# A recurrent cell's gate products with 32 moving columns in place of 64 in the first half of the time loop

## The chip, the cores and the metric

The kernel runs on one core of a Trainium2 chip. The metric is the device time of one execution in microseconds. The kernel before was timed three times: 880.72 us median, 880.04 lowest, 881.01 highest. A further execution was taken by the hardware profiler; all rows below are of that one.

## The reference

The input x has 4 sequences of 256 tokens with 256 features. Four things are computed in a row:

```python
# 1. GRU over time (256 steps), h of shape [4, 256]
r = sigmoid(i_r + h_r); z = sigmoid(i_z + h_z)      # h_* = h @ W_hh + b_hh, i_* = x_t @ W_ih + b_ih
n = tanh(i_n + r * h_n)
h = (1 - z) * n + z * h
# 2. differential attention on the GRU's outputs: rope, causal softmax twice, 16 heads
attn = rms_norm(attn1 - lam * attn2, ln_w, ln_b) * (1 - LAMBDA_INIT) @ Wo;  x = x + attn
# 3. block attention over 8 blocks, projection, layer norm with gamma and beta
# 4. x + mixture of 8 experts, ternary weights, 8-bit activations, one expert for each token
```

Step t of the GRU needs the state of step t-1, so its 256 steps can't run side by side.

## The kernel before

The 256 GRU steps are a loop of 32 iterations of U = 8 steps (`schedule`). The attention is a pipeline that runs in the same loop, behind the steps: iteration i projects the eight states of iteration i-1 (`project`, 36 products), and its eight units (4 sequences x 2 halves of the heads) are spread over the slots of the eight steps: `score` (float32 products of the query and the keys, then a mask), `turn` and `mix` (float32 products with the softmax weights and the values). Up to iteration 16 (HALF) there are at most 128 keys and L is P = 128; from iteration 17 on L is T = 256. One expert matrix is quantised in each of most iterations (ScalarE, VectorE, four transposes).

The order of the work on each engine is the order of the code; there is no scheduler. Engines wait for each other by semaphores. In one step s TensorE issues, in this order:

- `step` (lines 1237 to 1279): the products of the state `hp` with the recurrent weights `whp`, for the gates reset (`bank_R`, line 1266), update (`bank_Z`, line 1248, in `side`) and candidate (`bank_N`, line 1276). The state is held as two float16 parts, and so are the weights, so each gate needs several products. In the first half the reset gate takes 16 products, eight with the high part of the state (they wait for `hi_new`), then eight with the low part (they wait for `h_rdy`); update and candidate take eight each.
- `reset_in`: the input's share of the next step's reset gate, which must wait until ScalarE has read `bank_R` (`r_act`).
- the expert's products, and in the step s = 0 the projection.
- `score`, `turn` and `mix` of the units that are due in this slot.
- `update_in` and `candidate_in`, the input's share of the other two gates of the next step.

The state has only 4 sequences, so a reset product has 4 useful columns for each half of the output. The kernel writes the same result several times: `copies` gives a view of the bank in which the result stands every 32 columns, and the moving operand is broadcast. `wide` is the number of moving columns with the copies; only the first copy is read by anyone. It is 64 as long as L < T and 32 afterwards.

VectorE's part of a step is a chain of scans and small operations: `zsum` (waits for `bank_Z`), `nsum` (waits for `bank_N` and for ScalarE's tanh of the reset gate, `d0n`), `om`, `d0h`, `AT`, then the new state in two parts, `hp` (high, `hi_new`) and, after `h`, the low part (line 888, `h_rdy`), and then the attention's `rl`, `nmx` and `Cm`. ScalarE computes the three tanh of a step, the softmax exponentials, and copies `As`; in some steps it also has a long operation of the expert's matrix. From iteration 17, s = 1, on, the reset gate uses eight products as the update gate does (`side_by_side`) and VectorE has one scan more (`rsum`).

In iteration 17, step s = 0, `step` is still in the first half's form of sixteen reset products but with `wide` = 32. Iterations 0 and 1 have no attention or its beginning only; in iteration 0 the input's share of the gates for the second half of the time axis is still being computed (`input_gates`).

Of the kernel before, what the change touches and what calls it, by code (L numbers as in the profile page):

```python
# [14 lines left out]
B, T, D = 4, 256, 256  # L15
# [57 lines left out]
def adaln_attn_ffn(nc, x, cond, W_ih, W_hh, b_ih, b_hh, Wq, Wk, Wv, Wo, lq1, lk1, lq2, lk2, ln_w, ln_b,  # L73
                   rms_w, Wk2, Wo2, gamma, beta, router, wg, wu, wd, consts, out):
    with ExitStack() as ctx:
# [279 lines left out]
        def counter(i):  # L355

            known = {}

            def value(k):
                if k not in known:  # L360
                    known[k] = i * U + k
                return known[k]
            return value
# [5 lines left out]
        def side_by_side(s, L, Lp):  # L369

            return L == T and not (Lp == P and s == 0)
# [775 lines left out]
        def _(pe):  # L1147
# [212 lines left out]
            def iteration(i, recurrence, L, Lp, w):  # L1360
                v = counter(i)
                for s in range(U):
                    if recurrence:
                        step(v, s, 32 if L == T else 64, side_by_side(s, L, Lp))
                        if L < T:
                            reset_in(v, s + 1, L == T, side_by_side(s, L, Lp))
                    if isinstance(i, int) and i == 0:
# [35 lines left out]
            update_in(counter(0), 0)  # L1403
            candidate_in(counter(0), 0)
            schedule(pe, iteration)


# [152 lines left out]
```

## Time and profile before

| | |
|---|---|
| median of 3 runs | 880.72 us |
| lowest, highest | 880.04, 881.01 us |
| the profiled execution: time | 878.14 us |
| its span | 876.1 us |
| mean granted clock of TensorE | 0.953 of 2.4 GHz |
| TensorE products busy | 788.2 us, 90% |
| VectorE busy | 686.1 us, 78% |
| ScalarE busy | 462.8 us, 53% |
| GpSimd busy | 277.0 us, 32% |

Matmuls are pipelined: the busy time of one is longer than the distance from its start to the start of the next. So the cost of a group of products is read from the start of the group to the start of the next group, and not from the durations. In the timeline one row is a run of equal instructions; the number behind the start is the time from the start of the first to the end of the last. What stands in brackets is the time for which the engine sat idle before, and what it waited for. A float32 product is recorded as two instructions.

### The profile page before, as it was taken

How to read it: one execution, taken by the hardware profiler on the slowest of the kernel's cores; microseconds unless marked ns; L12 is line 12 of the kernel's file. 1: busy time of each engine (PE TensorE's matmuls, PEld its weight loads, DVE VectorE, ACT ScalarE, POOL GpSimd, SP SyncE). 2: the span in 40 equal slices, each digit the busy share in tenths (PEclk: the TensorE clock that was granted, in tenths of full speed). 3: DMA queues.
4: the chain of work that ended last, by engine and by line, in shares of the span. 5: the costliest groups of instructions: out<-in, count | busy, mean ns of one | idle time of the engine just before them, and what ended most of it. 6: DMA issues, size and time to landing. Idle time of an engine off the chain costs nothing.

```text
span 876.1 us, 38036 instructions
## 1 busy us (share of the span) xinstructions
PE 788.2 (90%) x12926; PEld 691.0 (79%) x12926; DVE 686.1 (78%) x3700; ACT 462.8 (53%) x1792; POOL 277.0 (32%) x692
## 2 busy tenths in 40 slices
PE   4387999999999999999999999999999999546986
PEld 2156899999999999999888888888888888335444
DVE  3856788888888887888888888888888886846695
ACT  2544466666656665665555666666555555404421
POOL 2330333333333333333333333333333333003440
PEclk9788999999999999999999999999999999675799
DMA  7100000000000000000000000000000000000000
GB/s 244 27 1 2 3 13 12 12 12 23 13 12 12 12 12 12 12 12 13 3 15 12 12 12 12 12 12 12 2 1 0 0 0 1 1 0 1 1 18 31
DMA packets 13185, 13.54 MB, mean 15 GB/s; under 512 B 2300, under 2 KB 12376, under 8 KB 13144
## 3 DMA queue, kind: packets, MB, share of 16 engines
q1 hardware_dynamic: 13144, 13.01, 4.7%
q8 instruction: 23, 0.38, 0.2%
q14 instruction: 18, 0.15, 0.1%
HBM read 11.96 MB, written 1.05 MB: 15 GB/s over the span
## 4 chain that ended last, share of the span: by engine, by line
PE 60%; DVE 23%; ACT 7%; issue 6%; DMA 1%; SPq 1%; DVEq 1%; POOL 0%; ACTq 0%; POOLq 0%
PE bank_R L1266 10%; PE bank_A L1315 6%; PE bank_Z L1248 6%; PE bank_M L1302 4%; PE bank_P L1289 4%; PE bank_O L1327 4%; PE bank_S L1302 4%; PE bank_N L1276 4%; PE bank_R L1248 3%; PE bank_A L1318 2%; DVE nsum L860 2%; DVE hp L860 2%; DVE d0h L876 2%; ACT d0n L593 2%; PE bank_O L1326 2%
## 5 line engine op out<-in xcount | busy, mean ns | idle before, releaser
L500 POOL TENSOR_TENSOR qb<-qT,cf 128x128 f32<-128x128 f32 x256 | 119.4, 473 | 142.8 <-DVE hp L888 107.4
L1315 PE MATMUL bank_A<-Cm,pr 128*128 128x64 f32 x768 | 128.3, 276 | 0.3 <-ACT As L614 0.3
L1266 PE MATMUL bank_R<-hp,whp 128*128 128x64 f16 x2192 | 120.0, 203 | 5.5 <-DVE hp L860 5.0
L1315 PEld LDWEIGHTS bank_A<-Cm,pr 128*128 128x128 f32 x768 | 105.8, 191 | 17.8 <-DVE Cm L927 2.4
L1248 PE MATMUL bank_Z<-hp,whp 128*128 128x64 f16 (+1 forms) x2048 | 112.0, 201 | 0.0
L614 ACT COPY As<-bank_A 128x192 f32<-128x192 f32 (+1 forms) x256 | 87.4, 342 | 37.5 <-PE bank_A L1318 37.1
L1266 PEld LDWEIGHTS bank_R<-hp,whp 128*128 128x128 f16 x2192 | 96.4, 98 | 13.3 <-DVE hp L860 7.4
L1327 PE MATMUL bank_O<-As 128*128 128x64 f32 x512 | 92.4, 262 | 0.4 <-DVE om L932 0.2
L1276 PE MATMUL bank_N<-hp,whp 128*128 128x16 f16 x2048 | 91.6, 174 | 0.0
L860 DVE TENSOR_TENSOR_SCAN nsum<-d0n,bank_N 128x48 f32<-128x48 f32 x256 | 64.6, 252 | 30.6 <-ACT d0n L593 29.5
L1248 PEld LDWEIGHTS bank_Z<-hp,whp 128*128 128x128 f16 x2048 | 87.0, 101 | 0.0
L860 DVE TENSOR_TENSOR_SCAN zsum<-d0z,bank_Z 128x24 f32<-128x24 f32 x256 | 49.2, 192 | 43.5 <-PE bank_Z L1248 43.4
L598 ACT ACTIVATE tz<-zsum 128x8 f32<-128x8 f32 x256 | 52.9, 207 | 56.7 <-DVE zsum L860 55.6
L1327 PEld LDWEIGHTS bank_O<-As 128*128 128x128 f32 x512 | 78.3, 193 | 0.9 <-issue 0.9
L600 ACT ACTIVATE d1h<-nsum 128x8 f32<-128x8 f32 x256 | 55.7, 217 | 37.4 <-DVE nsum L860 33.1
L1276 PEld LDWEIGHTS bank_N<-hp,whp 128*128 128x128 f16 x2048 | 74.2, 98 | 0.0
L1302 PE MATMUL bank_S<-ar_k,qb 128*128 128x128 f32 (+1 forms) x256 | 73.4, 368 | 0.0
L927 DVE TENSOR_TENSOR Cm<-selL,rl 128x64 f32<-128x64 f32 x256 | 72.9, 285 | 0.0
L1302 PE MATMUL bank_M<-ar_k,qb 128*128 128x128 f32 (+1 forms) x256 | 72.5, 365 | 0.0
L593 ACT ACTIVATE d0n<-rsum 128x8 f32<-128x8 f32 x119 | 25.7, 216 | 87.1 <-DVE rsum L860 87.1
L1318 PE MATMUL bank_A<-cf,ar_v 128*128 128x128 f32 x256 | 71.5, 279 | 0.0
L473 POOL TENSOR_TENSOR rp<-qkv,cf 128x128 f32<-128x128 f32 x32 | 14.0, 438 | 181.8 <-DVE rot L907 181.8
(348 smaller groups left out, 2188.3 us busy)
## 6 DMA issues: line engine op xcount, KB each, us to landing
ar_att<-in_L_ffn_wg SPq DMA_DIRECT2D x8, 256.0 KB, 2.7
ar_att<-in_L_ffn_wu SPq DMA_DIRECT2D x8, 256.0 KB, 2.6
ar_att<-in_L_ffn_wd SPq DMA_DIRECT2D x8, 256.0 KB, 2.5
xtb<-in_x SPq DMA_DIRECT2D x4, 256.0 KB, 5.2
out<-ar_v SPq DMA_DIRECT2D x32, 32.0 KB, 1.8
ar_whh<-in_L_cond_W_hh SPq DMA_DIRECT2D x1, 768.0 KB, 4.4
ar_wih<-in_L_cond_W_ih SPq DMA_DIRECT2D x1, 768.0 KB, 6.7
cf<-in_consts SPq DMA_DIRECT2D x1, 571.0 KB, 5.2
```

The lines of the kernel that those rows point to most:

```text
L500: g.tensor_tensor(qb[:, n % 4], qT[:, h, :, b].unsqueeze(1).broadcast_to([P, SM, U]), C["qmask"].unsqueeze(2).broadcast_to([P, SM, U]), AL ...
L600: a.activation(d1h[:, :, 0], nsum[:, :, 5], ACT.Tanh, scale=inv).then_inc(n_act, 1)
L614: a.copy(As[:, p, 0:w], bA[:, 0:w]).then_inc(at_cp, 1)
L860: scan = lambda o, d0, d1: nc.vector.tensor_tensor_scan(flat(o), flat(d0), d1, 0.0, ALU.mult, ALU.add)
L927: TT(Cm[:, p], selL[:], rl[:, p:p + 1].broadcast_to([P, 64]), ALU.mult).then_inc(c_rdy, 1)
L1248: last = mm(to[:, :, :, 0:2], w(g, m, k, wp), h[:, k, :, 1:3].unsqueeze(1).broadcast_to([P, wide // 8, B, 2]), start=False, stop=(k == KC ...
L1266: last = mm(copies(bR, wide // B)[:, :, o:o + B], w(0, m, k, wp), h[:, k, :, part].unsqueeze(1).broadcast_to([P, wide // B, B]), start=Fal ...
L1276: last = mm(bN[:, o:o + 24].rearrange("p (b d c) -> p b d c", d=2, c=3)[:, :, :, 0:2], w(2, m, k, wp), h[:, k, :, 1:3].unsqueeze(2).broadc ...
L1302: mm(bank[:, 0:L], qb[:, n % 4].rearrange("p h q -> p (h q)"), kT[:, h, b, 0:L], start=True, stop=False, skip_group_check=True)
L1315: mm(bA[:, c * 64:(c + 1) * 64], pr[:, n % 2, c * P:(c + 1) * P], Cm[:, n % 2], start=True, stop=True)
L1318: nc.tensor.transpose(bA[:, o:o + P], vT[:, h, b, L - P:L], ident).then_inc(at_mm, 1)
L1327: mm(bO[:, 0:64], As[:, n % 2, w:w + P], As[:, n % 2, w - 64:w], start=(L == P), stop=True).then_inc(o_mm, 1)
```

## The change

One argument of `step` in TensorE's program: in the first half too, the number of moving columns is 32.

```diff
@@ iteration(i, recurrence, L, Lp, w), TensorE
                 for s in range(U):
                     if recurrence:
-                        step(v, s, 32 if L == T else 64, side_by_side(s, L, Lp))
+                        step(v, s, 32, side_by_side(s, L, Lp))
                         if L < T:
                             reset_in(v, s + 1, L == T, side_by_side(s, L, Lp))
```

With it the reset products write 8 copies in place of 16 and the update products 4 in place of 8; the candidate products have no such argument. The number of instructions, their order, their waits and the first copy's place are as before. TensorE's program at one step of the first half, where `128x16x4` and `128x8x4x2` are the 64 columns and `128x8x4` and `128x4x4x2` the 32:

```order
 L1225 MATMUL bank_N<-btab,SI 128x8x3
 L1226 MATMUL bank_N<-gblk,SI 128x8x3
-L1266 MATMUL bank_R<-hp,whp 128x16x4 x16
-L1248 MATMUL bank_Z<-hp,whp 128x8x4x2 x8
+L1266 MATMUL bank_R<-hp,whp 128x8x4 x16
+L1248 MATMUL bank_Z<-hp,whp 128x4x4x2 x8
 L1276 MATMUL bank_N<-hp,whp 128x8x2 x8
 L1215 MATMUL bank_R<-gblk,SI 128x8 x3
```

Nothing moved; the two groups have other widths.

## Rows read from the trace of the kernel before

**Rows 1.** The page: busy time and instructions of each engine; TensorE's granted clock in 40 slices.

```profile
PE 788.2 (90%) x12926; PEld 691.0 (79%) x12926; DVE 686.1 (78%) x3700; ACT 462.8 (53%) x1792; POOL 277.0 (32%) x692
...
PEclk9788999999999999999999999999999999675799
```

**Rows 2.** Waits between 100 and 400 us: who waited for whom, us in total, times, longest.

```profile
DVE zsum L860 <- PE bank_Z L1248: 35.7, 87, 1.1
```

**Rows 3.** Timeline of TensorE: start, us, line, operation; 64-column gate products.

```profile
259.07 0.82 PE L1266 MATMUL bank_R<-hp,whp 128*128 128x64 f16 x16
259.73 0.50 PE L1248 MATMUL bank_Z<-hp,whp 128*128 128x64 f16 x8
260.06 0.37 PE L1276 MATMUL bank_N<-hp,whp 128*128 128x16 f16 x8
...
261.31 0.92 PE L1266 MATMUL bank_R<-hp,whp 128*128 128x64 f16 x16
...
265.15 1.21 PE L1289 MATMUL bank_P<-hist,wqp 128*128 128x64 f16 x36
266.20 0.47 PE L1302 MATMUL bank_S<-ar_k,qb 128*128 128x128 f32 x2
```

**Rows 4.** Timeline of TensorE: the first step of iteration 17, 32 columns.

```profile
407.73 0.57 PE L1266 MATMUL bank_R<-hp,whp 128*128 128x32 f16 x16
408.13 0.36 PE L1248 MATMUL bank_Z<-hp,whp 128*128 128x32 f16 x8
408.34 0.35 PE L1276 MATMUL bank_N<-hp,whp 128*128 128x16 f16 x8
```

**Rows 5.** Timeline of VectorE: the zsum scans of eight steps, idle time before each in brackets.

```profile
252.57 0.20 DVE L860 TENSOR_TENSOR_SCAN zsum<-d0z,bank_Z 128x24 f32<-128x24 f32 x1 [0.19 <-PE bank_Z L1248]
...
255.02 0.20 DVE L860 TENSOR_TENSOR_SCAN zsum<-d0z,bank_Z 128x24 f32<-128x24 f32 x1 [0.43 <-PE bank_Z L1248]
...
257.71 0.20 DVE L860 TENSOR_TENSOR_SCAN zsum<-d0z,bank_Z 128x24 f32<-128x24 f32 x1 [0.34 <-PE bank_Z L1248]
...
260.27 0.20 DVE L860 TENSOR_TENSOR_SCAN zsum<-d0z,bank_Z 128x24 f32<-128x24 f32 x1 [0.22 <-PE bank_Z L1248]
...
262.61 0.20 DVE L860 TENSOR_TENSOR_SCAN zsum<-d0z,bank_Z 128x24 f32<-128x24 f32 x1 [0.15 <-PE bank_Z L1248]
...
265.07 0.20 DVE L860 TENSOR_TENSOR_SCAN zsum<-d0z,bank_Z 128x24 f32<-128x24 f32 x1
...
268.34 0.20 DVE L860 TENSOR_TENSOR_SCAN zsum<-d0z,bank_Z 128x24 f32<-128x24 f32 x1 [1.07 <-PE bank_Z L1248]
```

**Rows 6.** Timeline of ScalarE: the reset gate's tanh of step 5.

```profile
257.71 0.16 ACT L596 ACTIVATE d0n<-bank_R 128x8 f32<-128x8 f32 x1
```

**Rows 7.** Timeline of TensorE in iterations 0, 1 and 2.

```profile
60.09 0.22 PE L1215 MATMUL bank_R<-gblk,SI 128*128 128x8 bf16 x3 [1.33 <-ACT d0n L596]
...
99.34 0.82 PE L1266 MATMUL bank_R<-hp,whp 128*128 128x64 f16 x16
```

**Rows 8.** Windows: busy time (x instructions) of PE, PEld, DVE, ACT, POOL; then the granted clock.

```profile
75.00:83.00 8.00, 6.58 (x111) 5.99 (x110) 6.83 (x34) 2.70 (x10) 0.72 (x2) 0.57 0.01 2
83.00:91.00 8.00, 6.78 (x149) 5.79 (x147) 4.69 (x29) 1.84 (x9) 1.97 (x7) 1.00 0.01 3
...
97.00:250.00 153.00, 151.27 (x3075) 146.37 (x3072) 123.67 (x770) 93.43 (x401) 52.27 (x145) 1.00 0.04 12
...
408.00:417.00 9.00, 8.34 (x182) 7.61 (x179) 7.92 (x52) 4.46 (x25) 2.42 (x7) 1.00 0.01 4
```

**Rows 9.** Timeline of TensorE at the lower clock: 64-column gate products, and float32 products.

```profile
76.47 1.03 PE L1266 MATMUL bank_R<-hp,whp 128*128 128x64 f16 x16 [0.68 <-DVE hp L860]
77.33 0.81 PE L1248 MATMUL bank_Z<-hp,whp 128*128 128x64 f16 x8
...
795.43 0.67 PE L1449 MATMUL bank_R<-cf,ar_k 128*128 128x128 f32 x2
795.89 0.86 PE L1455 MATMUL bank_M<-rT,ar_gates 128*128 128x8 f32 x4
```

## The prediction

> **What bounds the kernel now.** I read the page first. TensorE is busy for 90% of the span, VectorE for 78%, and TensorE's granted clock is full, 2.4 GHz, in all slices from the fifth to the thirty-third [rows 1]. Then the windows by stage: between 97 and 250 us TensorE is busy for 151.3 of 153 us, VectorE for 123.7, and the clock is 1.00 [rows 8]. So in the first half TensorE's queue is nearly always full. That does not make it the only bound. The recurrence closes through VectorE, which does its own attention work between the new state and the next `zsum`. What tells the two apart is the wait before `zsum`: where VectorE sat idle for the update gate's products, TensorE was late; where it did not, VectorE was. Between 100 and 400 us these waits are 35.7 us in 87 waits, the longest 1.1 us [rows 2]. The eight steps of one iteration show how they lie: 0.19, 0.43, 0.34, 0.22, 0.15, none, 1.07, and none in the eighth, whose row repeats the sixth's form [rows 5]. The long one follows the projection.
>
> The iterations 2 to 16 run from the first reset product at 99.34 us [rows 7] to the one at 407.73 us [rows 4]: 308.4 us for 15, 20.6 us each.
>
> **What the change removes, in TensorE's time.** At 64 columns the sixteen reset products take 259.73 - 259.07 = 0.66 us and the eight update products 260.06 - 259.73 = 0.33 us, 41 ns each [rows 3]. The trace before holds the changed form once, in the first step of iteration 17: 408.13 - 407.73 = 0.40 us for the same sixteen and 408.34 - 408.13 = 0.21 us for the eight, 25 ns each [rows 4]. So each step gives up 0.26 + 0.12 = 0.38 us of TensorE's time. There are 17 iterations of 8 such steps, 136. If TensorE were the bound in all, this would be 136 x 0.38 = 52 us. This is the upper end.
>
> The Trainium skill's page "TensorE: Matmul & The Clock Gate", section "Back-to-back issue gap", has the distance of two products as the columns divided by 2.4 GHz and 2.5 ns more, and for small ones a floor near 25 ns. For 64 columns this is 29 ns, and the projection's 36 products of 64 columns take 266.20 - 265.15 = 1.05 us, 29 ns each [rows 3]: there the trace agrees. For the gate products at 64 columns it does not, they take 41 ns. By the rule the change would be worth only 24 x 4 ns = 0.10 us in a step, an estimate of 13 us in all. I go by the rows, as both widths of the very same products stand in the trace.
>
> **What of it reaches the end.** TensorE's 0.38 us shorten the way from the state to `zsum`, and a step becomes shorter by that until VectorE is the later one. So step by step the gain is the smaller of 0.38 and the wait that stood there [rows 5]:
>
> - the step with 0.19 gives 0.19, the one with 0.43 gives 0.38, those with 0.22 and 0.15 give these;
> - the one with 0.34 gives only 0.04: the next scan, `nsum`, also needs the reset gate's tanh, which ended at 257.71 + 0.16 = 257.87 us because ScalarE had the expert's long operation before it, while `zsum` ended at 257.91 [rows 5, 6];
> - the two without a wait give nothing by themselves. But TensorE's lead grows over the one before the projection too, and the long wait of 1.07 has room for two steps' worth, 0.76.
>
> The sum is 0.19 + 0.38 + 0.04 + 0.22 + 0.15 + 0.76 = 1.74 us an iteration, of 20.6. For 15 iterations: 26 us.
>
> Iteration 0 gives almost nothing in its first six steps: TensorE sits idle for 1.33 us until ScalarE, which is converting the input's gates, has done the reset gate's tanh [rows 7]. Its last two steps and iteration 1 hang on the recurrence alone, TensorE being busy for only 6.8 of 8 us [rows 8]. There the eight late reset products and the update products are on the path: 0.13 + 0.12 = 0.25 us a step at least and 0.38 at most. For ten steps I take 3 us.
>
> Other edits there are none. The copies that fall away are read by nobody, no wait is added, and no queue gets another order. In total 29 us.
>
> **The sum.** The profiled execution took 878.1 us, 2.6 us less than the median of the runs. 878.1 - 29 = 849, and with the 2.6 us back, 852 us for the median. This case's own range is 845 to 862: the lower end if VectorE's own work, which partly waits for TensorE too, moves up with it; the upper if the waits under 0.25 us don't turn into time.
>
> **Rivals.**
>
> *The clock falls (slower).* The 32 copied columns less are work that TensorE no longer does, and the clock is granted by what it does. The clock was at its lower level, 1.2 GHz, around 76 to 82 us (0.57 in the window) after a stretch in which TensorE mostly waited [rows 8]. For it: in the changed kernel TensorE will have gaps in every step, as VectorE becomes the bound. Against it: between 83 and 91 us TensorE has the gate products alone, with gaps, and the clock is 1.00; between 408 and 417 us the kernel already runs 32 columns, with even fewer reset products and mostly 128 keys, and the clock is 1.00 too [rows 8]. Both stretches are short, and the first has 64 columns, so neither excludes it. Price: at the lower clock the gate products at 64 columns take (77.33 - 76.47)/16 = 54 ns in place of 41, and two float32 products of 128 columns take 795.89 - 795.43 = 0.46 us [rows 9]. From the candidate's start to the next reset product there are 261.31 - 260.06 = 1.25 us, of which some 1.0 is attention [rows 3]; doubled, with gate products of 32 columns near their old time, a step is about 3.1 us in place of 2.6. With the projection's double time this is 5 us an iteration more than before, 75 us over fifteen. The gain at the full clock is 26. So it decides from about a quarter of the time on: a quarter at the lower clock gives about 880 us, one half about 905, all of it about 955. Only in iterations 0 and 1 it would cost 1 to 3 us.
>
> The same page of the Trainium skill, section "Part 1: The HAM clock gate", speaks against this change: it has the lower clock as the default state, and activity as what releases it. Whether the rest suffices here only the changed kernel's rows can show; by that rule alone I could not choose between 852 and 905.
>
> *VectorE and ScalarE take back the small gains.* Only the waits of 1.07 and 0.43 turn into time, 0.76 + 0.38 = 1.14 us an iteration, 17 us, and with 2 us from iteration 1 the time is 862, range 860 to 868. For it: VectorE is busy for 81% of the time already, and in two of eight steps it never waits [rows 5, 8]. Against it: the waits are named and of one kind.
>
> *More than forecast.* Where TensorE comes earlier, the scores and the turned values come earlier, and VectorE's and ScalarE's idle time elsewhere shrinks too. If every wait for the update gate went, 35.7 us in 300, it would be 2.4 us an iteration, 37 us with 3 for the start: 841 us. The bound of 52 us gives 829.
>
> *Nothing.* The 25 ns of the one step are a chance of its neighbours, or VectorE is the bound already: 880 us.
>
> **How the numbers follow.** Forecast 0.57, clock 0.24, small gains taken back 0.11, more than forecast 0.05, nothing 0.03. The clock case is slower in 0.21 and a draw or faster in 0.03 (few lapses). A change within 0.2%, 1.8 us, can't be told from none. Faster: 0.57 + 0.11 + 0.05 + 0.02 = 0.75; same 0.04; slower 0.21. The range goes from 843 (of the larger gain most is left out, 0.04) to 892, which leaves out the clock case with more than about a third of the time low, 0.14.
>
> **What would show it.** Right: the clock 1.00 in all slices of the first half; reset and update products 25 ns apart; an iteration of 18.8 us and iteration 17 reached near 379 us; the waits of `zsum` for the update products nearly gone, and TensorE waiting for `hp` or the low part of the state instead. The last 470 us, from iteration 17 on, unchanged. Wrong: the clock at its lower level within iterations 2 to 16, with the steps of 3 us; or the waits of `zsum` gone and the step still 2.5 us, which would mean that the attention's chain over ScalarE is what I left out.

## The result: 12.5 us faster, not 29

| | before | after |
|---|---|---|
| median of 4 runs | 880.87 us | 868.33 us |
| lowest, highest | 880.04, 886.33 us | 867.45, 869.62 us |
| the profiled execution: time, span | 878.1, 876.1 us | 869.6, 867.6 us |
| mean granted clock | 0.953 | 0.923 |

The ratio is 0.9856, 95% interval 0.9829 to 0.9883. The direction was forecast, the size was not: 12.5 us in place of 29. 868 us lies within the range that was given and outside the likeliest case's own, 845 to 862.

The two profiled executions lie on opposite sides of their medians, 2.7 us below for the kernel before and 1.3 above for the changed one. So the profiles are 8.5 us apart where the medians are 12.5 apart, and 4 us of the shortfall that the tables of profiles show below belong to these two executions alone.

The page of the changed kernel, to be read beside [rows 1]:

```profile
PE 766.4 (88%) x12926; PEld 660.3 (76%) x12926; DVE 683.6 (79%) x3700; ACT 461.1 (53%) x1792; POOL 278.2 (32%) x692
...
PEclk9765699989989999999999999999999999765799
```

The instructions are the same in number. TensorE is busy for 22 us less. The row of the clock has two things that [rows 1] has not: the low slices at the start go deeper and one slice further (97656 in place of 97889), and two slices in the first half, the ninth and the twelfth, are at 8.

**The products.** One step of the changed kernel, the timeline of TensorE:

```profile
184.45 0.56 PE L1266 MATMUL bank_R<-hp,whp 128*128 128x32 f16 x16
184.85 0.36 PE L1248 MATMUL bank_Z<-hp,whp 128*128 128x32 f16 x8
185.06 0.35 PE L1276 MATMUL bank_N<-hp,whp 128*128 128x16 f16 x8
```

0.40 us for the sixteen and 0.21 us for the eight, 25 and 26 ns each, as [rows 4] had it.

**The waits.** The changed kernel between 100 and 390 us; columns as in [rows 2]:

```profile
DVE zsum L860 <- PE bank_Z L1248: 14.7, 23, 1.0
PE bank_R L1266 <- DVE hp L888: 5.8, 29, 0.2
DVE nsum L860 <- ACT d0n L596: 4.9, 14, 0.4
```

VectorE waited for the update gate 87 times, 35.7 us; now it does 23 times, 14.7 us. Fifteen of these are the long wait behind the projection, together 9.4 us: it fell from 1.07 to about 0.63 us. Most of the rest stands in the iterations at the lower clock. TensorE now waits for the low part of the state. Both were forecast. The third row is not in the waits of before: `nsum` now waits for ScalarE in fourteen of the iterations, 0.35 us each time.

**The time by stage.** The marks are the starts of the projections in the two profiled executions, that is the first product of line 1289 in iterations 2 and 17:

| | before | after | change |
|---|---|---|---|
| start to iteration 2's projection | 100.6 us | 106.8 us | +6.2 |
| iterations 2 to 16 (to iteration 17's projection) | 307.9 | 292.1 | -15.9 |
| the rest of the span | 467.6 | 468.7 | +1.2 |
| span | 876.1 | 867.6 | -8.5 |

The rest was between 467.4 and 469.0 us in all kernels that compute the reference's result, so its 1.2 us are within its scatter. Of the 6.2 us at the start, 1.7 stand ahead of the first product with the recurrent weights, where the two kernels are the same:

```profile
43.69 1.01 PE L1266 MATMUL bank_R<-hp,whp 128*128 128x64 f16 x16
```
```profile
45.38 0.59 PE L1266 MATMUL bank_R<-hp,whp 128*128 128x32 f16 x16
```

The first is of the kernel before, the second of the changed one. In the other twelve kernels of this document this product starts at 45.6 to 46.4 us, so the profiled execution of before was early. The change accounts for the other 4.5 us.

An iteration of before takes 20.55 us. Of after, most take 19.15 us, and three take 21.05, 21.11 and 19.98. Three of the changed kernel's iterations in the view of windows (busy time as in [rows 8], then the granted clock):

```profile
88.30:106.82 18.52, 17.18 (x360) 15.59 (x361) 12.93 (x74) 6.53 (x32) 6.42 (x18) 0.63 0.01 4
145.20:164.33 19.13, 18.10 (x414) 17.22 (x413) 16.55 (x105) 12.47 (x54) 7.22 (x21) 1.00 0.04 14
164.33:185.38 21.05, 20.07 (x414) 19.25 (x413) 16.59 (x106) 12.47 (x54) 7.34 (x21) 0.84 0.04 12
```

The first is iteration 1, the other two are neighbours that do the same work (414 products each), and the one whose mean clock is 0.84 takes 1.9 us longer. The three long iterations together cost 62.14 - 3 x 19.15 = 4.7 us; I call them lapses.

So there are three differences from the forecast: the start lost 4.5 us (6.2 in these two profiles) where 3 were to be won; a clean iteration gives 1.40 us, where 1.74 was forecast; and the lapses cost 4.7 us.

### The profile page after: what moved, and what is told of

Read it like the earlier page. It is cut to its first block, busy times and chain, and to the rows that moved or that the text cites. A ratio compares the mean times of both kernels' runs of the same rounds, so it can differ in the third digit from the quotient of the medians.

```text
span 867.6 us, 38036 instructions
## 1 busy us (share of the span) xinstructions
PE 766.4 (88%) x12926; PEld 660.3 (76%) x12926; DVE 683.6 (79%) x3700; ACT 461.1 (53%) x1792; POOL 278.2 (32%) x692
## 4 chain that ended last, share of the span: by engine, by line
PE 47%; DVE 30%; ACT 10%; issue 8%; DMA 1%; SPq 1%; DVEq 1%; POOL 0%; ACTq 0%; POOLq 0%
PE bank_A L1315 5%; PE bank_P L1289 4%; PE bank_S L1302 4%; PE bank_R L1266 4%; PE bank_M L1302 3%; DVE nsum L860 3%; PE bank_Z L1248 3%; PE bank_N L1276 3%; DVE hp L860 3%; PE bank_O L1327 3%; PE bank_R L1248 3%; DVE d0h L876 2%; DVE h L860 2%; DVE hp L888 2%; PE bank_A L1318 2%
## 5 line engine op out<-in xcount | busy, mean ns | idle before, releaser
L1315 PEld LDWEIGHTS bank_A<-Cm,pr 128*128 128x128 f32 x768 | 107.7, 194 | 18.3 <-DVE Cm L927 2.4
L1266 PE MATMUL bank_R<-hp,whp 128*128 128x32 f16 x2192 | 87.2, 183 | 7.8 <-DVE hp L888 6.0
L1248 PE MATMUL bank_Z<-hp,whp 128*128 128x32 f16 x2048 | 93.7, 185 | 0.0
L1276 PE MATMUL bank_N<-hp,whp 128*128 128x16 f16 x2048 | 89.6, 174 | 0.0
L1266 PEld LDWEIGHTS bank_R<-hp,whp 128*128 128x128 f16 x2192 | 70.1, 97 | 13.1 <-DVE hp L888 9.4
L1248 PEld LDWEIGHTS bank_Z<-hp,whp 128*128 128x128 f16 x2048 | 71.1, 97 | 0.0
L888 DVE TENSOR_TENSOR hp<-h,hp 128x8 f16<-128x8 f32 x256 | 47.4, 185 | 29.6 <-DVE h L860 0.2
L927 DVE TENSOR_TENSOR Cm<-selL,rl 128x64 f32<-128x64 f32 x256 | 70.7, 276 | 0.0
L1276 PEld LDWEIGHTS bank_N<-hp,whp 128*128 128x128 f16 x2048 | 70.0, 96 | 0.0
L940 DVE TENSOR_REDUCE AT<-om 128x8 f32<-128x64 f32 x256 | 68.6, 268 | 1.2
```

The lines of the kernel that those rows point to most:

```text
L927: TT(Cm[:, p], selL[:], rl[:, p:p + 1].broadcast_to([P, 64]), ALU.mult).then_inc(c_rdy, 1)
L940: nc.vector.tensor_reduce(AT[:, h].rearrange("p (q b) -> p q b", b=B)[:, :, b], om[:, n % 2].rearrange("p h q -> p q h"), AX_X, ALU.add).t ...
L1248: last = mm(to[:, :, :, 0:2], w(g, m, k, wp), h[:, k, :, 1:3].unsqueeze(1).broadcast_to([P, wide // 8, B, 2]), start=False, stop=(k == KC ...
L1266: last = mm(copies(bR, wide // B)[:, :, o:o + B], w(0, m, k, wp), h[:, k, :, part].unsqueeze(1).broadcast_to([P, wide // B, B]), start=Fal ...
L1276: last = mm(bN[:, o:o + 24].rearrange("p (b d c) -> p b d c", d=2, c=3)[:, :, :, 0:2], w(2, m, k, wp), h[:, k, :, 1:3].unsqueeze(2).broadc ...
L1315: mm(bA[:, c * 64:(c + 1) * 64], pr[:, n % 2, c * P:(c + 1) * P], Cm[:, n % 2], start=True, stop=True)
```

## The experiments

Each kernel was timed beside the kernel before on the same chip; the ratios are to that. "Clean" is the usual length of one of iterations 2 to 16 in the profiled execution (those from 3 to 15 at the full clock nearly all agree within 0.1 us), "lapses" the number of these iterations in which the mean clock was below 0.95, "start" where iteration 2's projection begins, "clock 57-90" the granted clock from 57 to 90 us. These columns are of one profiled execution of each kernel.

| kernel | median, us | ratio, 95% | start | clock 57-90 | clean | lapses |
|---|---|---|---|---|---|---|
| before | 880.8, 881.2, 880.1 | 1 | 100.6 | 0.90 | 20.55 | 0 |
| changed | 868.3 | 0.9856 (0.9829-0.9883) | 106.8 | 0.56 | 19.15 | 3 |
| wide_in_0_1 | 866.0 | 0.9829 (0.9806-0.9852) | 103.3 | 0.90 | 19.15 | 3 |
| narrow_in_0_1 | 885.0 | 1.0054 (1.0034-1.0074) | 104.9 | 0.69 | 20.55 | 0 |
| cols_48 | 866.1 | 0.9824 (0.9800-0.9847) | 102.5 | 0.84 | 19.50 | 0 |
| reset_32_update_64 | 866.8 | 0.9829 (0.9807-0.9851) | 107.8 | 0.71 | 19.37 | 0 |
| reset_64_update_32 | 876.5 | 0.9941 (0.9919-0.9964) | 105.1 | 0.79 | 20.13 | 0 |
| small_refill | 863.0, one run | - | 106.8 | 0.60 | 19.00 | 3 |
| refill_at_6 | 859.3 | 0.9771 (0.9749-0.9793) | 105.3 | 0.71 | 18.88 | 1 |
| step_4_alone | 857.3 | 0.9739 (0.9721-0.9757) | 106.7 | 0.72 | 18.86 | 0 |
| wide_in_0_1_and_step_4 | 856.4 | 0.9720 (0.9695-0.9746) | 104.1 | 0.90 | 18.87 | 0 |
| wide_01_s4_refill_6 | 857.0 | 0.9730 (0.9709-0.9750) | 103.8 | 0.90 | 18.87 | 0 |
| wide_in_0_1_and_step_6 | 869.3 | 0.9867 (0.9832-0.9901) | 103.7 | 0.90 | 19.41 | 4 |
| wide_01_s4_48 | 862.9 | 0.9809 (0.9782-0.9836) | 102.3 | 0.90 | 19.15 | 3 |

### The start: 64 columns back in iterations 0 and 1, and 32 there alone

```diff
# wide_in_0_1
-                        step(v, s, 32, side_by_side(s, L, Lp))
+                        step(v, s, 64 if isinstance(i, int) and i < 2 else 32, side_by_side(s, L, Lp))
# narrow_in_0_1, against the kernel before
-                        step(v, s, 32 if L == T else 64, side_by_side(s, L, Lp))
+                        step(v, s, 32 if L == T or (isinstance(i, int) and i < 2) else 64, side_by_side(s, L, Lp))
```

> 64 columns in iterations 0 and 1, 32 in iterations 2 to 16. Theory (the change gains in iterations 2 to 16 and loses at the start, where the clock falls to 1.2 GHz): the projection of iteration 1 starts near 81.5 us as in the kernel before, not at 88.3 as in the changed one, and iterations 2 to 16 take some 292 us as in the changed kernel; with the 0.6 us that iteration 1 gained given back, and 7 us of the start regained, the time is about 862 us, 6 below the changed kernel and 18 to 19 below the one before. Rival (the late start is an accident of the profiled execution, or comes from elsewhere): about 868 us.

> 32 columns in iterations 0 and 1 alone, 64 in iterations 2 to 16: the other part of the change. Theory: this part alone makes the kernel slower, by 5 to 7 us, to 886 to 888 us, with a granted clock of 0.5 in most of 57 to 90 us. Rival (gate products of half the width only help there, as predicted, 3 us): 878 us.

With 32 columns in iterations 0 and 1 alone the kernel is slower than before, 1.0054 (1.0034 to 1.0074), 4.8 us by that ratio, and iteration 2 starts 4.3 us later. A loss of 5 to 7 us was expected. With 64 there and 32 elsewhere it is at 866.0 us, between the 862 that were expected and the rival's 868; iteration 2 starts 3.5 us earlier than in the changed kernel, and the medians are 2.3 us apart with intervals that overlap. With step 4 left at 64 columns as well (below), the same edit of the start is worth 0.8 us (856.4 against 857.3), which is no difference. So the start's part is a loss in the kernel in which it stands alone, and its size is uncertain.

The profiles tell it better if they are counted from the first product with the recurrent weights. From there to iteration 2's projection it takes 56.3 to 57.7 us in the six kernels with 64 columns in iterations 0 and 1, and 58.8 to 61.4 in the four with 32. The loss is 1 to 5 us. The windows of the start, in the order before, changed, narrow_in_0_1, wide_in_0_1:

```profile
57.00:90.00 33.00, 25.42 (x404) 19.91 (x402) 21.97 (x91) 15.66 (x37) 2.21 (x7) 0.90 0.01 2
```
```profile
57.00:90.00 33.00, 24.39 (x287) 15.45 (x286) 18.54 (x70) 14.14 (x30) 1.15 (x3) 0.56 0.01 1
```
```profile
57.00:90.00 33.00, 24.19 (x334) 16.50 (x334) 20.25 (x77) 14.83 (x35) 1.18 (x3) 0.69 0.01 2
```
```profile
57.00:90.00 33.00, 25.34 (x372) 19.30 (x372) 21.97 (x84) 15.79 (x38) 1.16 (x3) 0.90 0.01 2
```

TensorE did 404 products in these 33 us before and 287 after, at a granted clock of 0.90 and of 0.56. The second and the third kernel have the same program in iterations 0 and 1 and differ by 0.13, so with 32 columns the clock varies from one execution to the next. How this takes time shows the timeline of TensorE in iteration 0, first of the changed kernel, then of the kernel before:

```profile
61.89 0.22 PE L1215 MATMUL bank_R<-gblk,SI 128*128 128x8 bf16 x3 [1.69 <-ACT d0n L596]
61.97 3.76 PE L1167 MATMUL bank_A<-ar_x,ar_wih 128*128 128x512 f32 x4
65.52 0.23 PE L1219 MATMUL bank_Z<-gblk,SI 128*128 128x24 bf16 x1
65.60 0.19 PE L1225 MATMUL bank_N<-btab,SI 128*128 128x24 bf16 x1
```
```profile
60.16 1.96 PE L1167 MATMUL bank_A<-ar_x,ar_wih 128*128 128x512 f32 x4
61.96 0.18 PE L1219 MATMUL bank_Z<-gblk,SI 128*128 128x24 bf16 x1
```

The same four products of the input's gates take 61.96 - 60.16 = 1.80 us before and 65.52 - 61.97 = 3.55 us after. The state's next products stand behind them in TensorE's queue, so each such step costs 1.75 us more. In both kernels TensorE idles for over a microsecond in each step here, for ScalarE; only with 32 columns does the clock not hold. The new state of step 6, first before, then changed:

```profile
75.98 0.43 DVE L860 TENSOR_TENSOR_SCAN hp<-d0h,d1h 128x24 f16<-128x24 f32 x1
```
```profile
82.92 0.21 DVE L860 TENSOR_TENSOR_SCAN hp<-d0h,d1h 128x24 f16<-128x24 f32 x1
```

From the first product with the recurrent weights to there it takes 32.3 us before and 37.5 after: all of the loss, 5.2 us, lies in the first seven steps, beside the input's gates. From there to iteration 2's projection the changed kernel is the faster one, 23.9 against 24.6 us, though its clock in iteration 1 is 0.63 against 0.96.

The Trainium skill's page "TensorE: Matmul & The Clock Gate", section "Part 1: The HAM clock gate", has the lower clock as the default and activity as what releases it. The windows agree with it: with the same instructions but for their columns the clock is 0.90 in all six kernels with 64 columns in iterations 0 and 1, and 0.56 to 0.71 in the four with 32.

### The middle: 48 columns, and one gate at a time

```diff
# cols_48, against the kernel before
-                        step(v, s, 32 if L == T else 64, side_by_side(s, L, Lp))
+                        step(v, s, 32 if L == T else 48, side_by_side(s, L, Lp))
# reset_32_update_64: 32 columns for the reset gate, 64 for the update gate (the new last argument of `step`)
+                        step(v, s, 32, side_by_side(s, L, Lp), 32 if L == T else 64)
# reset_64_update_32
+                        step(v, s, 32 if L == T else 64, side_by_side(s, L, Lp), 32)
```

> 48 columns in the whole first half, the step between. The clock theory has two terms that move against each other: TensorE's time for a gate product lies between 25 and 41 ns, about 30 to 33 ns, which still lets most of the 1.4 us an iteration through (VectorE and ScalarE were later anyway), and the clock in iteration 0 is kept more often than with 32 and the three lapses after it are fewer. Expected 860 to 866 us. Rival (columns do nothing for the clock, only the products' time counts): halfway in time, 874 us, and the clock as in the changed kernel.

> 32 columns in the reset products alone of the first half, 64 in the update products: one term of the sum, 16 x 16 ns = 0.26 us of TensorE's time a step. By the prediction's rule (the smaller of the wait before zsum and what TensorE saves): 0.19 + 0.26 + 0.04 + 0.22 + 0.15 + 0.52 = 1.38 us an iteration, 19.2 us; with more columns than in the changed kernel the lapses should be fewer. 862 to 866 us. Rival (the products' cost is not additive; the first eight reset products are hidden by the wait for the state's low part): 0.13 + 0 a step, an iteration near 19.9 us, 871 us.

> The other term: 32 columns in the update products alone, 0.12 us of TensorE's time a step. By the rule: 0.12 + 0.12 + 0.04 + 0.12 + 0.12 + 0.24 = 0.76 us an iteration, 19.8 us, no lapses, 869 to 871 us. Rival: as long as TensorE is the bound in most steps, the whole 0.12 x 8 = 0.96, 19.6 us, 866 us.

At 48 columns a step's products stand in the timeline of TensorE so:

```profile
265.08 0.69 PE L1266 MATMUL bank_R<-hp,whp 128*128 128x48 f16 x16
265.61 0.42 PE L1248 MATMUL bank_Z<-hp,whp 128*128 128x48 f16 x8
265.86 0.36 PE L1276 MATMUL bank_N<-hp,whp 128*128 128x16 f16 x8
```

0.53/16 = 33 ns and 0.25/8 = 31 ns. The clean iteration is 19.50 us, 0.35 longer than with 32, there is no lapse, and the start is at 0.84: 866.1 us, at the edge of what was expected (860 to 866) and not to be told from the changed kernel.

The Trainium skill's page "TensorE: Matmul & The Clock Gate", section "Back-to-back issue gap", makes the distance the columns divided by 2.4 GHz and 2.5 ns more, and about 25 ns for small ones. An estimate from it is 29, 23 to 25 and 25 ns for 64, 48 and 32. For the gate products the runs show 41, 31 to 33 and 25: it agrees at 32 and is short above.

The reset gate alone gives 1.18 us in a clean iteration (20.55 - 19.37), the update gate alone 0.42 us. Neither has a lapse. The rule of the sum had given 1.38 and 0.76, so both fell short, and the second missed its expected time by far (876.5 us in place of 869 to 871). Most of both shortfalls is one step: in step 4, from one `hp` scan to the next, before takes 2.57 us and each of the three kernels with a part of the change, or both, takes 2.83, where the rule had 0.04 less than before. With 0.30 us taken off for it, the rule gives 1.08 and 0.46, to be compared with the measured 1.18 and 0.42.

Together the parts are 1.60 us, and the change of both gives 1.40. Step 4 does not explain this, as its loss counts twice in the 1.60 and once in the 1.40. It fits the rule's other half: where one part has used up a wait, the other finds none (1.38 and 0.76 are 2.14, for both the rule has 1.74). What holds step 4 the next experiments show.

### The fourth step: a VectorE scan behind GpSimd's product

In the changed kernel, seven of eight steps are within 0.2 us of the length that before's step less its share of the forecast's sum [rows 5] gives; step 4 (from one `hp` scan to the next) takes 236.95 - 234.12 = 2.83 us where 2.53 was expected and before had 2.57. Rows of the timeline of the changed kernel, GpSimd, VectorE and ScalarE, in order of time:

```profile
233.92 0.43 POOL L458 COPY gblk<-ar_gates 128x288 bf16 x1
...
234.12 0.29 DVE L860 TENSOR_TENSOR_SCAN hp<-d0h,d1h 128x24 f16<-128x24 f32 x1
...
234.31 0.47 POOL L500 TENSOR_TENSOR qb<-qT,cf 128x128 f32<-128x128 f32 x1
234.34 0.50 DVE L860 TENSOR_TENSOR_SCAN h<-d0h,d1h 128x24 f32<-128x24 f32 x1
...
235.38 0.81 ACT L621 ACTIVATE ar_att<-ar_att,wlim,wsi 128x512 f32<-128x512 f32 x1 [0.52 <-DVE wsi L951]
...
236.10 0.16 ACT L596 ACTIVATE d0n<-bank_R 128x8 f32<-128x8 f32 x1
...
236.36 0.26 DVE L860 TENSOR_TENSOR_SCAN nsum<-d0n,bank_N 128x48 f32<-128x48 f32 x1 [0.35 <-ACT d0n L596]
```

To be read backwards: `nsum` waits 0.35 us for the reset gate's tanh; this stood behind the expert's operation of 0.81 us on ScalarE; that waited 0.52 us for VectorE's `wsi`, which is queued behind the scan `h`; and `h` takes 0.50 us where it usually takes 0.18. It ends at 234.84, 0.06 after GpSimd's product ends. Two edits test this chain. One puts 64 columns back in step 4 alone (later products, so a later state); the other leaves 32 columns in all steps and moves GpSimd's copy of the gates (`refill`) from slot 3 to slot 6, which changes when GpSimd's products run. A third makes the copy a third as large; it leaves out the shares of the update and candidate gates, so its states are wrong, and only its times in step 4 are used here. Its 863.0 us are one profiled execution and not compared with the medians.

```diff
# step_4_alone; wide_in_0_1_and_step_4 adds "or (isinstance(i, int) and i < 2)"
+                        step(v, s, 64 if L == P and s == 4 else 32, side_by_side(s, L, Lp))
# refill_at_6, to the changed kernel
-                    if s == 3 and recurrence:
+                    if s == (6 if L == P else 3) and recurrence:
                         refill(i, v, 0, ga_used, ga_rdy)
# small_refill, to the changed kernel: only the reset gate's share is copied
+                        pool.wait_ge(ga_used, v(8))
+                        g.tensor_copy(gblk[:, 0:4, 0], gtab[:, bass.ds(i * U + U, 4), 0]).then_inc(ga_rdy, U)
```

> As the first of these, and 64 columns also in step s = 4 of each iteration of the first half, the step before the longest pause of TensorE (it waits for ScalarE's tanh behind the expert's long operation), at which each lapse of the clock began in the changed kernel. Theory: the lapses (three, together about 4.7 us) go, and the wider products cost nothing or next to it, since ScalarE is the later one in this step: 858 us, the clock 1.00 from iteration 2 to 16, and every iteration 19.1 to 19.3 us. Rival (the lapses start whenever the load of several steps is low, not at that pause): as the first of these, 862, or 1 to 2 us more for the wider products.

> 64 columns in step 4 of iterations 0 to 16 and 32 elsewhere, iterations 0 and 1 included. Tells how the gain of 12 us of the run with both parts over the changed kernel is shared. Theory: the start costs 4 us, as measured alone (885.0 against 880.8), and the rest, 8 us, is the iteration of 18.87 in place of 19.15 (4.2 us) and the lapses that are gone (4 to 5 us): 860 us, no lapse from iteration 2 on. Rival (the start decides where the lapses come): lapses again, 864 or more.

> The changed kernel (32 columns in the whole first half) with GpSimd's first refill moved from slot 3 to slot 6 in iterations 1 to 16. In slot 3 it stands ahead of the queries that TensorE's score now waits for (0.2 us once an iteration) and next to the slow scans of step 4. Theory (in step 4 GpSimd's queue has come onto the path, by its lateness and by the slow scans beside it): the queries come 0.4 us earlier, step 4 lasts 2.5 to 2.6 us in place of 2.83, the iteration falls from 19.15 to 18.85 to 19.0, 864 to 866 us with the start and the lapses as they are. Rival (only the ScalarE operation behind step 4 counts): 19.15 and 868.

> The changed kernel with GpSimd's first refill of the input gates cut to a third: only the reset gate's share of steps 0 to 3 is copied, those of the update and candidate gates keep the first block's values. In the changed kernel the scan h of step 4 takes 0.50 us in place of 0.18 while that copy runs, the expert's long operation on ScalarE starts later by it, and the step lasts 2.83 us in place of the predicted 2.53. If VectorE and GpSimd are in each other's way there, the scan falls back to about 0.2 and the iteration from 19.15 to 18.8 to 18.9 us, and the lapses, which began in the pause of that step, change with it. Rival (the scan is slow for another reason, ScalarE or a wait inside it): nothing changes, 19.15.

Timelines of the same place, first wide_in_0_1_and_step_4:

```profile
228.04 0.22 DVE L860 TENSOR_TENSOR_SCAN hp<-d0h,d1h 128x24 f16<-128x24 f32 x1
...
228.16 0.50 POOL L500 TENSOR_TENSOR qb<-qT,cf 128x128 f32<-128x128 f32 x1
228.18 0.17 DVE L860 TENSOR_TENSOR_SCAN h<-d0h,d1h 128x24 f32<-128x24 f32 x1
...
228.93 0.82 ACT L621 ACTIVATE ar_att<-ar_att,wlim,wsi 128x512 f32<-128x512 f32 x1 [0.23 <-DVE wsi L951]
...
229.91 0.25 DVE L860 TENSOR_TENSOR_SCAN nsum<-d0n,bank_N 128x48 f32<-128x48 f32 x1 [0.35 <-ACT d0n L596]
```

Then refill_at_6:

```profile
228.10 1.30 POOL L500 TENSOR_TENSOR qb<-qT,cf 128x128 f32<-128x128 f32 x3 [0.24 <-POOL qT L486]
...
229.11 0.35 DVE L860 TENSOR_TENSOR_SCAN hp<-d0h,d1h 128x24 f16<-128x24 f32 x1
...
229.39 0.18 DVE L860 TENSOR_TENSOR_SCAN h<-d0h,d1h 128x24 f32<-128x24 f32 x1
...
230.11 0.81 ACT L621 ACTIVATE ar_att<-ar_att,wlim,wsi 128x512 f32<-128x512 f32 x1 [0.26 <-DVE wsi L951]
...
231.09 0.25 DVE L860 TENSOR_TENSOR_SCAN nsum<-d0n,bank_N 128x48 f32<-128x48 f32 x1 [0.35 <-ACT d0n L596]
```

Then small_refill:

```profile
233.19 0.21 DVE L861 TENSOR_TENSOR_SCAN hp<-d0h,d1h 128x24 f16<-128x24 f32 x1
233.22 0.47 POOL L500 TENSOR_TENSOR qb<-qT,cf 128x128 f32<-128x128 f32 x1
...
233.31 0.45 DVE L861 TENSOR_TENSOR_SCAN h<-d0h,d1h 128x24 f32<-128x24 f32 x1
```

The distances in step 4, from the start of `hp`, in us (the remaining starts of before and small_refill were read from the same view):

| kernel | to the expert's operation | from there to `nsum` | to `nsum` | clean iteration |
|---|---|---|---|---|
| before | 1.00 | 0.98 | 1.98 | 20.55 |
| changed | 1.26 | 0.98 | 2.24 | 19.15 |
| small_refill | 1.12 | 0.98 | 2.10 | 19.00 |
| refill_at_6 | 1.00 | 0.98 | 1.98 | 18.88 |
| wide_in_0_1_and_step_4 | 0.89 | 0.98 | 1.87 | 18.87 |

From the expert's operation on it is 0.98 us in all five, so what the scans lose in front of it is lost to the step. Against the changed kernel the step is 0.14, 0.26 and 0.37 us shorter and the clean iteration 0.15, 0.27 and 0.28. (In the last, the 64 columns cost 0.08 us of it again in the step ahead of step 4's `hp`, 2.48 in place of 2.40 us.)

So the chain holds, and one reading of it fell: it is not the copy that slows `h`. In small_refill the copy is done before `h` starts, and `h` still takes 0.45 us, beside the product `qb`. What the copy holds is `hp`: 0.29 us in the changed kernel, ending at 234.41, 0.06 after the copy, and 0.21 in small_refill. In all of the rows above in which a scan is slow it ends 0.06 or 0.07 us after GpSimd's operation (`h`: 234.84 and 234.78; `hp`: 229.46 and 229.40; `h`: 233.76 and 233.69), whatever its own start. It is held until GpSimd is through, and not slowed in proportion.

Such meetings are not new with the change. In the kernel before, in the same step, it is `hp` that meets the product, and `h` comes behind it and takes 0.17 us:

```profile
255.82 0.46 POOL L500 TENSOR_TENSOR qb<-qT,cf 128x128 f32<-128x128 f32 x1
...
255.99 0.36 DVE L860 TENSOR_TENSOR_SCAN hp<-d0h,d1h 128x24 f16<-128x24 f32 x1
```

The two scans take 0.36 + 0.17 = 0.53 us there and 0.29 + 0.50 = 0.79 in the changed kernel. The 0.26 between them is what step 4 loses. In the fourteen kernels 312 of the scans `hp` and `h` of iterations 2 to 16 take more than 0.24 us, and each of them ends 0.06 or 0.07 us after an operation of GpSimd that had begun before it. In wide_in_0_1_and_step_4 the two records start 0.02 us apart as well, yet `h` takes 0.17 us and GpSimd's product 0.50 us, where it took 0.46 to 0.47 in the other kernels: there VectorE seems to have come first. Starts that near together can't be put in order from the records, so this half is read from the durations.

One kernel shows both outcomes in neighbouring iterations. These are steps 4 of iterations 10 and 11 of reset_32_update_64, then the windows of the two iterations:

```profile
273.81 0.47 POOL L500 TENSOR_TENSOR qb<-qT,cf 128x128 f32<-128x128 f32 x1
273.83 0.51 DVE L860 TENSOR_TENSOR_SCAN h<-d0h,d1h 128x24 f32<-128x24 f32 x1
...
293.17 1.07 POOL L500 TENSOR_TENSOR qb<-qT,cf 128x128 f32<-128x128 f32 x2
293.19 0.18 DVE L860 TENSOR_TENSOR_SCAN h<-d0h,d1h 128x24 f32<-128x24 f32 x1
```
```profile
263.01:282.39 19.38, 18.62 (x418) 17.92 (x415) 16.64 (x105) 12.45 (x54) 7.24 (x21) 1.00 0.05 14
282.39:301.47 19.08, 18.57 (x417) 17.92 (x414) 16.35 (x105) 12.44 (x54) 7.24 (x21) 1.00 0.04 14
```

With the same program and the full clock, the one iteration of fifteen in which `h` is not held is 0.30 us shorter than its neighbour (there the first of GpSimd's two products takes 0.50 us). In wide_in_0_1_and_step_6, `h` is free in two iterations, and they take 19.15 and 19.14 us in place of 19.41. So the held scan is the cause of the lost time, apart from anything else that the edits do.

The Trainium skill's page "SBUF — State Buffer", section "SBUF: two separate sides", has a pair of ports that VectorE and GpSimd share as a lock: with two inputs in SBUF, as the scan `h` has, VectorE's instruction and one of GpSimd that reads SBUF exclude each other, and whoever comes first keeps it for the whole instruction. The ends just quoted agree with it, and so do the durations of GpSimd's product where `h` was not held.

The mean of the `h` scans between 110 and 380 us is 0.216 to 0.224 us in each of the eight kernels in which step 4 of iterations 2 to 16 has 32 or 48 columns for at least one gate and the copy stays in slot 3; it is 0.181 or 0.182 us in the four with 64 columns in step 4 or the copy in slot 6, and 0.194 and 0.195 in the two that have 64 columns in all steps of these iterations, where the `h` of step 3 is the held one (0.29 us) and not that of step 4. So each half of the change by itself makes `h` of step 4 meet the product.

Two of the expectations were too high: refill_at_6 was to be at 864 to 866 us and is at 859.3 (its profile has one lapse in place of three), and step_4_alone was to be at 860 and is at 857.3. For wide_in_0_1_and_step_4 858 were expected (856.4), but with iterations of 19.1 to 19.3 us and not 18.87.

### Is it step 4, or any 64 columns?

```diff
# wide_in_0_1_and_step_6
+                        step(v, s, 64 if (isinstance(i, int) and i < 2) or (L == P and s == 6) else 32, side_by_side(s, L, Lp))
# wide_01_s4_48
+                        step(v, s, 64 if isinstance(i, int) and i < 2 else 48 if L == P and s == 4 else 32, side_by_side(s, L, Lp))
```

> 64 columns in iterations 0 and 1 and in step s = 6 of the others, in place of s = 4. Two readings of the run with step 4 (856.4 us) are told apart. Reading A: the lapses of the clock begin at the pause behind step 4, and the wider products help because they stand there; then with step 6 the lapses come as with 32 everywhere (two or three, 1 to 2 us each) and the time is 865 to 867 us, with an iteration of 19.1 to 19.3. Reading B: any more columns in the iteration keep the clock; then there are no lapses, and the time is 861 to 863. In both, the iteration of 18.87 us is not reached, since it came from step 4's scans no longer colliding with GpSimd's copy; if it is reached, that reading is wrong.

> 64 columns in iterations 0 and 1, 48 in step 4 and 32 in the other steps. Between the run with 64 in step 4 (856.4, no lapse, 18.87 us) and that with 32 there (866.0, lapses, 19.15 us). If what matters is how much the step before the pause holds, half of the addition may or may not keep the clock: no lapse and 18.9, 856 to 858 us, or one or two lapses, 860 to 862.

64 columns in step 6 cost 0.26 us in an iteration (19.41 against 19.15), and there are four lapses: 869.3 us, above both readings that had been put down. 64 columns in step 4 save 0.28 us and there are none. So the gain comes from that one step's timing and not from more activity of TensorE as such. 48 columns in step 4 are too few: `h` has its mean of 0.222 us, the iteration 19.15, and lapses come thrice (862.9 us, where 862 was the upper end of what was expected).

### Both remedies together

This is 64 columns in iterations 0 and 1 and in step 4, and the copy in slot 6.

> The fastest so far (64 columns in iterations 0 and 1 and in step 4) with the refill in slot 6. There the scans of step 4 are already at 0.2 us, so if the wider products helped by moving the two engines apart, little is left: 18.8 us an iteration, 855 to 857 us. If the refill's lateness is a cost of its own: 18.6, 853.

857.0 us, within the interval of wide_in_0_1_and_step_4 (856.4) and step_4_alone (857.3). As expected (855 to 857), the remedies do not add; either takes the same wait away. The three can't be told apart. The simplest, 64 columns in step 4 and 32 elsewhere, takes 2.6% from the kernel before (ratio 0.9739, 0.9721 to 0.9757) and is 11 us below the changed kernel.

## Why the prediction was wrong in its size

**The price of the products: right.** 0.66 and 0.33 us became 0.40 and 0.21. The row of iteration 17 [rows 4] was the right one, and by the estimate from the issue gap it would have been about a quarter of it. That this estimate's 13 us for the whole change stand near the measured 12.5 is chance.

**"Iteration 0 gives almost nothing in its first six steps", and "for ten steps I take 3 us": wrong, together in sign.** The sum put the first term at nothing, at the clock of before. The first seven steps cost 5.2 us by the profiles, as the clock falls there. The steps behind them, with iteration 1, gain 0.7 in place of 3: the start loses 4.5 us in this profile and 1 to 5 in the others. The forecast had seen that TensorE waits 1.33 us in each of these steps [rows 7] and that the clock is low soon after [rows 8], and had written under the rival that iterations 0 and 1 would "cost 1 to 3 us" in that case. What was not looked at were the long float32 products of the input's gates, which stand between two steps in TensorE's queue and take 3.55 in place of 1.80 us at the lower clock. With the gain that fails to come, and the 1.7 us that have nothing to do with the change, this is 9.2 of the 20.6 us that the profiles fall short of the forecast. In the medians, which fall short by 16.5 us, the start's share is likely smaller.

**"1.74 us an iteration": 1.40.** The rule of the sum, the smaller of 0.38 and the wait, nearly holds in total: with the copy moved and 32 columns in every step the iteration gains 20.55 - 18.88 = 1.67 us. Step by step it holds less well, and that the total fits is partly luck. From one `hp` scan to the next the step with the projection gained 0.57 where the sum had 0.76, the one with the wait of 0.43 gained 0.25 where it had 0.38, and three others gained 0.10, 0.32 and 0.24 where it had nothing, 0.22 and 0.15.

The term that failed is that of step 4. The sum had 0.04 for it, since `nsum` also waits for the tanh behind ScalarE's long operation. It was treated as fixed in time, relative to the state. It is not: the operation starts when VectorE has passed `h`, and with the earlier state it is now `h`, and not `hp`, that meets GpSimd's product. Step 4 loses 0.26 us where it was to gain 0.04; refill_at_6 gives back 0.27. Over fifteen iterations the shortfall is 5.1 us, 4 to 4.5 of it from this step.

**The clock in iterations 2 to 16: the rival, in a small part.** The forecast took 1.00 throughout. Three of the fifteen iterations have a lapse, together 4.7 us. The rival's price for a low clock was about right: 5 us more than before for an iteration wholly at the lower clock is 6.8 more than the forecast's 18.8, and a lapse of 1.9 us, with the clock low for about a third of its time, makes an estimate of 6 for the whole. But the rival was weighed mostly as decisive, with 0.03 for few lapses, and the likeliest case had none. Where one of them begins shows the changed kernel's timeline of TensorE, and the windows around it:

```profile
177.00 0.24 PE L1215 MATMUL bank_R<-gblk,SI 128*128 128x8 bf16 x3 [0.35 <-ACT d0n L596]
177.20 0.77 PE L1302 MATMUL bank_M<-ar_k,qb 128*128 128x128 f32 x2
```
```profile
176.50:177.00 0.50, 0.15 (x6) 0.05 (x3) 0.20 (x1) 0.50 (x3) 0.00 (x0) 0.99 0.00 0
177.00:177.50 0.50, 0.50 (x4) 0.48 (x5) 0.45 (x4) 0.21 (x3) 0.00 (x0) 0.50 0.00 0
```

It begins right behind the pause of 0.35 us that step 4 leaves. But the pause is there in each iteration, and in the kernels without a lapse too (0.36 us in wide_in_0_1_and_step_4). The five kernels with three or more lapses have both this pause and the held `h` scan in step 4. The two halves of the change and cols_48 have the held scan with a shorter pause, 0.21 to 0.23 us, and no lapse. The four kernels with the pause and a free `h` have one lapse or none. That it takes both is an account that fits these profiles; it is not shown, nor is why one iteration lapses and its equal neighbour doesn't. The cause of the lapses stays open.

**The small waits, the rest, the other engine.** The short waits before `zsum` went as the sum said, and the long one shrank by 0.44 us in place of 0.76. TensorE waits for the low part of the state. The second half is unchanged within 1.2 us. Of the profile's signs for "right" the clock failed (0.8 in two slices), and so did the iteration of 18.8 us (19.15) and iteration 17's start (398.9 and not 379 us, of which 6 + 3 come from the start with the 1.7 ahead of it, 5 from the clean iteration and 5 from the lapses).

| profiles, us | forecast | measured |
|---|---|---|
| start | -3 | +6.2 (1.7 of it not from the change) |
| iterations 2 to 16, clean | -26.1 | -20.6 |
| lapses | 0 | +4.7 |
| rest | 0 | +1.2 |
| span | -29 | -8.5 |

## What to carry to other kernels

When a step of a chain comes earlier, look at what it will meet on the other engines, and above all at pairs of VectorE and GpSimd operations that meet or nearly meet: 0.38 us of TensorE's time taken out of the wrong step made it 0.26 us longer, and leaving that one step as it was made the kernel 11 us faster. The mean of a group hides this, 0.222 against 0.182 us here; what shows it is a row well above its usual length that ends just behind one of GpSimd. Price a saving on TensorE separately in the stages in which it mostly waits: there the saved time may be worth nothing and the clock all. Where a stretch at the lower clock can't be excluded, price what else stands in TensorE's queue in that stretch, not only the products that were changed.

## What the runs showed of the hardware

- The distance of broadcast gate products whose result is written in copies is 41 ns at 64 columns, 31 to 33 at 48 and 25 at 32, though a projection product of 64 columns takes 29 [rows 3].
- A scan of VectorE with two inputs in SBUF that meets a product or a copy of GpSimd isn't slowed in proportion but held to its end: 0.18 us became 0.29 to 0.51, and 0.20 became 0.29 to 0.36, each time ending 0.06 or 0.07 us after GpSimd. Where VectorE's scan was not held although its record begins 0.02 us behind GpSimd's, GpSimd's product took 0.50 us in place of 0.46.
- With the same instructions, the granted clock from 57 to 90 us was 0.90 in six kernels with 64 columns in iterations 0 and 1, and 0.56, 0.60, 0.69 and 0.71 in four with 32. One profile each gave 0.84 at 48 columns, and 0.71 and 0.79 with either gate alone at 32.
- The clock can lapse in a stretch in which TensorE is busy for 95% of the time (18.10 of 19.13 us in the clean neighbour), for 1.9 us an iteration, and not in the next iteration of the same work.
